# A wait of GpSimd on VectorE's row products in group 1 of a graph-attention kernel

### What does this kernel compute?

```python
adj = dep_type_matrix != 0
dep_emb = dep_emb_table[dep_type_matrix]
hi_t = einsum(h, W1_w[:HID]) + einsum(dep_emb, W1_w[HID:]) + W1_b
hj_t = einsum(h, W2_w[:HID]) + einsum(dep_emb, W2_w[HID:]) + W2_b
relevance = sum(hi_t * hj_t, axis=-1)
A = softmax(where(adj, relevance, NEG), axis=2)
h_syn = relu(einsum('bij,bjd->bid', A, h) @ gcn_w + gcn_b)
return layernorm(x + h_syn @ Wo_w + Wo_b)
```

### Which lines change?

In group 1, after the split of the output weights, GpSimd waits until `xu_ready` is 3: VectorE has then ended the row products of groups 0, 1 and 2. Behind the wait stand the bias of group 0, the mask of group 2 and the low part of x of group 3.

```diff
                 if static(g, 1):
                     pool.wait_ge(wo_hi_ready, 1)
                     pool.tensor_tensor(wo_lo[:], wo_sb[:], f32(wo_hi[:]), ALU.subtract).then_inc(wo_lo_ready, 1)
+                    pool.wait_ge(xu_ready, g + 2)
                 elif not (static(g, 0) or static(g, LAST)):
                     pool.wait_ge(y_ready, HALVES * (g - 1))
                 if not static(g, 0):
```

### What does the profiler show before the change?

How to read it: one execution, slowest core, us unless ns; L and a number is a source line. 1 busy time by engine, 2 the same in 40 slices (tenths; PEclk the granted TensorE clock), 3 DMA queues, 4 the chain that set the end, 5 groups by cost and what they waited for, 6 DMA issues and landing times.

```text
span 373.5 us, 9937 instructions
## 1 busy us (share of the span) xinstructions
PE 364.9 (98%) x3827; PEld 317.0 (85%) x3827; DVE 280.3 (75%) x773; ACT 180.2 (48%) x371; POOL 145.7 (39%) x108
## 2 busy tenths in 40 slices
PE   8999989999999999999999999999999999999994
PEld 5787888988989898898989889898988989898893
DVE  1559998677785867778586777858677786877956
ACT  1656717255182724618263461816347181625562
POOL 1603931715235171522617143261714327141814
PEclk9999999999999999999999999999999999999998
DMA  7995005453453555344355534546553444550033
GB/s 233 351 333 173 26 4 183 168 177 112 146 172 101 183 168 177 99 151 158 118 183 168 172 101 130 166 133 183 168 153 114 126 160 149 170 170 4 2 128 129
DMA packets 43268, 55.48 MB, mean 149 GB/s; under 512 B 10352, under 2 KB 37488, under 8 KB 43248
## 3 DMA queue, kind: packets, MB, share of 16 engines
q1 hardware_dynamic: 42448, 54.30, 45.8%
q10 hardware_dynamic: 800, 0.90, 0.7%
HBM read 42.61 MB, written 12.58 MB: 148 GB/s over the span
## 4 chain that ended last, share of the span: by engine, by line
PE 98%; DVE 1%; POOL 0%; ACT 0%; issue 0%
PE banks L463 28%; PE banks L465 27%; PE banks L464 26%; PE banks L517 7%; PE banks L483 7%; PE banks L557 2%; PE banks L546 1%; PE banks L567 0%; ACT gt_sb L713 0%; PE banks L602 0%; PE banks L578 0%; DVE stats L847 0%; DVE xt_sb L842 0%; POOL rstd L1142 0%; DVE onehot L833 0%
## 5 line engine op out<-in xcount | busy, mean ns | idle before, releaser
L1132 POOL TENSOR_TENSOR y_sb<-y_sb,wob_sb 128x1536 f32<-128x1536 f32 x15 | 52.9, 3524 | 84.7 <-DVE y_sb L864 73.7
L764 ACT CAST z_hi<-banks 128x512 fp32r<-128x512 f32 x48 | 26.6, 588 | 94.2 <-PE banks L517 88.5
L842 DVE TENSOR_TENSOR y_sb<-banks,y_sb 128x384 f32<-128x384 f32 x60 | 33.4, 556 | 43.7 <-PE banks L465 43.7
L463 PE MATMUL banks<-wo_hi,hs_hi 128*128 128x384 f32 x180 | 60.6, 337 | 1.1 <-DVE y_sb L842 1.1
L464 PE MATMUL banks<-wo_lo,hs_hi 128*128 128x384 f32 x180 | 60.5, 336 | 0.0
L465 PE MATMUL banks<-wo_hi,hs_lo 128*128 128x384 f32 x180 | 60.5, 336 | 0.0
L463 PE MATMUL banks<-z_hi,gcn_hi 128*128 128x512 f32 x144 | 58.3, 405 | 0.0
L463 PE MATMUL banks<-xt_hi,m_hi 128*128 128x512 f32 x144 | 57.2, 397 | 0.0
L465 PE MATMUL banks<-xt_hi,m_lo 128*128 128x512 f32 x144 | 56.4, 392 | 0.0
L465 PE MATMUL banks<-z_hi,gcn_lo 128*128 128x512 f32 x144 | 56.4, 392 | 0.0
L1120 POOL TENSOR_TENSOR xt_lo<-xt_sb,xt_hi 128x1536 fp32r<-128x1536 f32 x15 | 53.4, 3558 | 7.4 <-ACT xt_hi L707 7.4
(11 more groups left out here) (103 smaller groups left out, 615.3 us busy)
## 6 DMA issues: line engine op xcount, KB each, us to landing
x_sb<-in_x_dram SPq DMA_DIRECT2D x16, 768.0 KB, 4.7
xt_sb<-in_x_t_dram SPq DMA_DIRECT2D x15, 768.0 KB, 6.5
y_sb<-in_x_dram SPq DMA_DIRECT2D x15, 768.0 KB, 4.5
out_dram<-y_sb SPq DMA_DIRECT2D x30, 384.0 KB, 2.5
adj_sb<-in_adj_dram SPq DMA_DIRECT2D x32, 64.0 KB, 3.1
xt_sb<-in_x_t_dram SPq DMA_DIRECT2D x2, 384.0 KB, 6.4
xt_sb<-in_x_dram SPq DMA_DIRECT2D x1, 768.0 KB, 5.4
w2t_sb<-in_w_t_dram SPq DMA_DIRECT2D x3, 192.0 KB, 4.6
```

What stands on the lines that cost most here:

```text
L463: pe.matmul(acc, a_hi, b_hi, start=first, stop=False)
L764: act.copy(by_graph(z_hi[:, f, :]), mixed(f)).then_inc(zhi, 1)
L842: dve.tensor_tensor(y_home(g, slot)[:, q, :], out_bank(g, q)[:, 0:HID], y_home(g, slot)[:, q, :], ALU.add).then_inc(added, 1)
L1132: pool.tensor_tensor(y_home(g, slot), y_home(g, slot), wob_sb[:].rearrange("p (o n) -> p o n", o=1).to_broadcast([P, PAIRS, HID]), ALU.add ...
```

### How long did it take before?

| What | Value |
| --- | --- |
| median of 3 runs | 376.55 us (375.86 to 376.65) |
| profiled execution, its own time | 375.37 us |
| its span in the profile | 373.5 us |
| PE (TensorE) busy | 364.9 us (98%) |
| DVE (VectorE) busy | 280.3 us (75%) |
| ACT (ScalarE) busy | 180.2 us (48%) |
| POOL (GpSimd) busy | 145.7 us (39%) |
| chain that ended last, share of PE | 98% |

### What was predicted before the run?

TensorE was taken to bound the kernel, busy 98% of the span; closing its 1.30 us hole gave 376.55 - 1.3 = 375.25 us, range 374.7 to 376.1.

### Did it help?

The edit hardly moved the run time (-0.42%).

With the wait the kernel takes 374.5 us (median of 6 runs, 373.71 to 374.83); the kernel before took 376.2 us beside it (6 runs, 375.57 to 376.65). The ratio is 0.9958, 95% interval 0.9948 to 0.9968: by the ratio 1.58 us less (376.2 x 0.0042), with 1.2 to 2.0 us inside the interval. The two medians themselves lie 1.70 us apart. The profiled execution took 374.34 us, with a span of 372.5 us.

A forecast was written before the change was run, and what follows sets the result against it.

The forecast's parts named there:

- the two engines shut each other out: Row products before the first residual sum: beside GpSimd's bias and low part of x they took 2.87 and 3.86 us, undisturbed 0.55.
- the whole stop closes: Fourth output product of group 0: first sum ends at 49.05, before TensorE wants the bank at 49.89, so 1.30 us goes.
- nothing new waits: After the wait: mask ends near 49.1, low part of x near 52.9, and their readers come later.
- The rival: Sums and statistics shut out until 52.9: hole grows by about 1.9 us, 378.4 us; slower by over 0.2% had chance 0.05.
- the last sum: Whole kernel: 376.55 us before, less the 1.3 us hole reaching the end, gives 375.25 us.
- The base: Time of the kernel before the change, taken as 376.55 us, from which the gain was subtracted.

### Why was the prediction right in its mechanism and short in its size?

**The main cause of the measured outcome** is one stop of TensorE in group 1 that the wait removes, worth 1.42 us. Four output products share three PSUM banks there, so the fourth needs the first residual sum, and VectorE came late to that sum because GpSimd's elementwise work had held up its row products for 5.8 us (2.87, 0.74 and 3.86 us instead of 0.55 each). Two kernels show this from both sides. With the wait left out and the products' row operand read from PSUM instead of SBUF (so with other numbers in it), the products took 0.55 us beside a working GpSimd, the stop was gone and the time fell to a ratio of 0.9963. With the same wait put behind all of GpSimd's work of that group, the first and the third product took 2.88 and 3.86 us, the stop was there and the ratio was 1.0009. Not all of the 5.8 us had to go: with the wait put between the bias and the mask, the first product still took 2.90 us, the others 0.55, and the ratio was 0.9963.

**That the two engines shut each other out: right.** The product that met GpSimd's bias took 2.87 us, and the one that met the low part of x took 3.86. The Trainium skill, page "SBUF — State Buffer", section "SBUF: two separate sides", calls the pair of ports shared by VectorE and GpSimd "an exclusive lock, not a bandwidth split", taken by a VectorE instruction with two SBUF inputs against a GpSimd one that reads SBUF. The traces agree: 0.54 us with one operand in PSUM, 2.9 us with both in SBUF, beside the same bias of 3.5 us.

**That the whole stop closes: right.** The prediction had the sum run from 48.5 to 49.05, ahead of the moment at which TensorE wants the bank, 49.89. It ran from 48.81 to 49.37, and TensorE wanted the bank at 50.24; this trace starts 0.35 us later, so both kept their distance to the start within 0.05 us. About 0.9 us of slack is left, so a bias that ends still earlier brings nothing: with the wait behind the bias the sum started at 47.20 and the kernel took the same 374.4 us.

**That nothing new waits: right.** The low part of x ended at 52.62 (52.9 was said), and from 54 to 364 us TensorE is busy for 310.00 of 310 us before and after. The rival, that sums and statistics would be held up by the delayed low part, did not occur: the sums that ran beside it took 0.54 to 0.56 us. They read one operand from PSUM. Its price was off too. By the prediction's own times the first sum ran from 48.5, ahead of the low part's start near 49.1; and a sum that started at 52.9 instead of 50.59 would have been 2.3 us later, where a hole larger by 1.9 was said.

**The step that failed: the two numbers of the last sum, 376.55 - 1.3, the base above all.** The base, 376.55 us, was the median of three runs. Over six runs, these three among them, the same kernel had 376.2, and its profiled execution took 375.37. The start of the traces, up to the first output product, spreads by 1.05 us whatever the kernel, so three runs do not fix a base to a few tenths of a us. With 376.2 in its place the same sum gives 374.9, and the same range begins at 374.35, below the measured 374.5. So it is the base that decides whether the result lies inside.

**The gain was mis-sized as well.** The sum held 1.30 us for the stop, the late start of one matmul. A stop also slows the restart: the next matmul came 0.28 us behind instead of 0.17. The stretch from the first output product to the mix of the next group shrank from 7.75 to 6.33 us, that is 1.42 us, and the last instruction of TensorE moved by 1.41 us against the same mark. With this alone put right, 376.55 - 1.42 = 375.13, the range would still have missed.

**The time and its range.** 375.25 us was said, with 374.7 as the low end; 374.5 was measured, so the range missed it by 0.2 us. The 0.75 us between forecast and result have three parts: 0.35 are the base (376.55 against 376.2), 0.12 are the restart (1.42 against 1.30), and the other 0.28, 1.70 us between the medians less 1.42, are not accounted for by any mechanism seen here. They may be spread: 1.42 us lie inside the measured interval of 1.2 to 2.0 us, and the same kernel measured once more gave a ratio of 0.9962, 1.43 us less than before. The low end allowed for a gain of 1.85 us off that one base, and nothing beyond it for the base itself to be off.

**How little of the freed time arrives.** VectorE's busy time fell by 5.6 us (280.3 to 274.7), the time behind the first output product by 1.4. The rest was slack: VectorE now waits 3.62 us for the bias.

### What carries over to other kernels?

When instructions of one form have very unequal durations, hold them against the other engine's timeline: VectorE's time behind a GpSimd instruction is booked as busy, so a table of idle times does not show it, while a row product of 2.9 or 3.9 us among others of 0.55 does. The loss is worth curing only where something waits for the held-up engine; here a stop of TensorE priced it, 1.42 us of 5.8. Keep long elementwise work of GpSimd off the stretch in which VectorE reads two SBUF operands, or put one of these operands in PSUM; and take the price of a stop from the stretch around it (1.42 us here), not from the idle time alone (1.14 us). A forecast in tenths of a us also needs a base from more than three runs when the runs spread by 0.8 us.

### What did the runs show of the hardware that was not expected?

The hold-up goes both ways and by turns. In the kernel with the wait behind the low part, the first product ended at 46.79, 0.42 us after the bias. The mask, started at 46.34, took 0.72 us, where in the changed kernel it takes 0.40 beside a sum that reads one operand from PSUM. The second product took 0.74, and the low part of x 3.81 instead of 3.51. The rows read as if each waiting instruction got its turn when the other engine's ended, although that engine had a next one ready. So here GpSimd lost about 0.3 us to a short VectorE instruction, and VectorE 3.3 us to a long one of GpSimd.

After a stop of 1.3 us the first matmul took 0.44 to 0.45 us instead of 0.34 at a granted clock of 1.00, and the next came 0.11 us later than usual. This was seen at the one stop of this kind, in the kernel before and in the one with the wait behind the low part. The loads of the weights (PEld) show what differs. Kernel before, timeline of PEld:

```profile
51.19 0.19 PEld L463 LDWEIGHTS banks<-wo_hi,hs_hi 128*128 128x128 f32 x1 [1.45 <-DVE y_sb L842]
51.30 0.19 PEld L464 LDWEIGHTS banks<-wo_lo,hs_hi 128*128 128x128 f32 x1
```

The load waited for the sum too, and starts at 51.19 with its matmul. The one behind it starts at 51.30, 0.17 us ahead of its matmul at 51.47, and in the changed kernel the load of the fourth output product starts at 50.07, also 0.17 us ahead of its matmul at 50.24. That the load which was not made ahead is the reason for the 0.11 us fits these rows, and was not tested.

What looks like one more such collision is left in both kernels: an elementwise maximum of two SBUF operands on VectorE, beside the low part of x of group 2. The kernel after has it so in the timelines of VectorE and GpSimd:

```profile
35.57 3.30 DVE L916 TENSOR_TENSOR adj_max<-adj_max,adj_sb 128x256 int32<-128x256 int32 x1
...
57.50 0.42 DVE L916 TENSOR_TENSOR adj_max<-adj_max,adj_sb 128x256 int32<-128x256 int32 x1
```

```profile
34.82 3.75 POOL L1120 TENSOR_TENSOR xt_lo<-xt_sb,xt_hi 128x1536 fp32r<-128x1536 f32 x1 [6.21 <-ACT xt_hi L707]
```

3.30 us (3.29 in the kernel before) against 0.42 for the same operation one group later. TensorE shows no wait beside it, nor up to the fourth output product; whether it costs time was not tried.
